# One more fp32 product pair split into two halves in a DLRM tower, with its low half made by GpSimd

## The edit

In layer 1, the native pair of g = 3 is split as well, so that layer 1 has four native pairs where it had five; both pairs of g = 3 are now split. VectorE writes its product to zb (now two buffers) in place of zf, ScalarE rounds it, and GpSimd makes its low half between its gathers. TensorE runs the three passes of this pair last in layer 1, and those of g = 1 ahead of g = 3, where they ran ahead of g = 4. The second layer-0 product goes from GpSimd to VectorE, which makes it right after the first, ahead of layer 2. GpSimd adds up the row numbers of its gathers earlier (three chunks at the start, the others a chunk ahead), and the stretches of gathers between the low halves are cut anew (2, 3 and 5 where they were 3 and 7). w1_sb has one more group of tiles, which lengthens the load of the split weights of layer 1 by a fifth. The ring of native product buffers gets a fixed list of slots, since a chunk now has nine of them.

```diff
-BY_POOL = {1: (1,), 2: (1, 3)}
-POOLS = sum(len(g) for g in BY_POOL.values())
-SPLITS = 2 * NG1 - POOLS
+FLOATS = {1: (0, 1, 2, 4), 2: (0, 1, 2, 3, 4)}
+BY_DVE = {1: (0, 2, 3, 4), 2: (0, 2, 4)}
+BY_POOL = {1: (1, 3), 2: (1, 3)}
+EXTRA = (1, 3)
+ZB_RING = 2
+NATIVES, SPLITS, POOLS = (sum(len(g) for g in kind.values()) for kind in (FLOATS, BY_DVE, BY_POOL))
+ZF_SLOTS = (0, 1, 2, 3) * 3 + (0, 1, 2) * 2
...
+        rows_first = sb("rows_first", [P, 3, NG], I32)
...
-        zb = sb("zb", [P, H, CN])
+        hl0 = sb("hl0", [R0, T0, 2, CN], F32R)
+        zb = sb("zb", [P, ZB_RING, H, CN])
...
-        w1_sb = sb("w1_sb", [P, 2, NG1, H, L], F32R)
+        w1_sb = sb("w1_sb", [P, 2, NG1 + 1, H, L], F32R)
...
+        def zb_slot(layer, g):
+            return zb[:, listed(BY_POOL, layer, g) % ZB_RING]
+
+        def zf_place(layer, q, g):
+
+            return q * NATIVES + listed(FLOATS, layer, g)
+
+        def zf_reuse(place):
+
+            back = 1
+            while ZF_SLOTS[place - back] != ZF_SLOTS[place]:
+                back += 1
+            return min(back, C_RING)
...
+            def make_rows(i, q):
+
+                if not known(i, 1):
+
+                    pool.wait_ge(gathered[q], i * (NG * 16))
+                pool.tensor_tensor(rows_sb[:, q, :], ids_sb[:, bass.ds((i * 2 + q) * NG, NG)],
+                                   bases_sb[:], ALU.add).then_inc(rows_ready, 1)
+
             def begin_gather(i, q):
                 if not known(i, 0):
                     pool.wait_ge(xT_written[q], i * (3 * 16))
-                pool.tensor_tensor(rows_sb[:, q, :], ids_sb[:, bass.ds((i * 2 + q) * NG, NG)],
-                                   bases_sb[:], ALU.add).then_inc(rows_ready, 1)
-                pool.wait_ge(rows_ready, i * 2 + (q + 1))
                 pool.sem_inc(gathers_begun, 1)
-            def gather(q, gathers):
+                pool.wait_ge(rows_ready, 1 if known(i * 2 + q, 0, 1, 2) else i * 2 + (q - 1))
+                pool.sem_inc(gathers_begun, 1)
+
+            def gather(q, gathers, rows=None):
+                rows = rows_sb[:, q, :] if rows is None else rows
                 for g in gathers:
                     n = min(P, (F - GF * g) * CB)
                     pool.indirect_dma_start(
                         out=emb[0:n, q, g, :], out_offset=None, in_=table,
-                        in_offset=bass.IndirectOffsetOnAxis(ap=rows_sb[0:n, q, g:g + 1], axis=0),
+                        in_offset=bass.IndirectOffsetOnAxis(ap=rows[0:n, g:g + 1], axis=0),
                     ).then_inc(gathered[q], 16)
             def product(c, k):
@@ -421,18 +452,24 @@
                 if not (known(c, 1) and k < 2):
                     pool.wait_ge(lo0_made, (c - 1) * K0 + (k - 1))
+                if k == 2:
+
+                    pool.wait_ge(z0_made, c * (K0 - 1) + 1)
...
+            pool.tensor_tensor(rows_first[:], ids_sb[:, 0:3 * NG].rearrange("p (c g) -> p c g", g=NG),
+                               bases_sb[:].unsqueeze(1).to_broadcast([P, 3, NG]), ALU.add).then_inc(rows_ready, 1)
             for c in range(3):
                 begin_gather(c // 2, c % 2)
-                gather(c % 2, range(NG))
+                gather(c % 2, range(NG), rows_first[:, c, :])
+            make_rows(1, 1)
...
                         rest0(pool, 1, 0)
+                        rest_b(1, 0, 3)
                         product(1, 2)
                         begin_gather(1, 1)
                         gather(1, range(NG))
+                        make_rows(2, 0)
...
                     if gathers:
                         begin_gather(i + 1 + q, 1 - q)
-                        gather(1 - q, range(0, 3))
+                        gather(1 - q, range(0, 2))
                     if not known(c, 1):
                         rest_b(1, c, 1)
                     if gathers:
-                        gather(1 - q, range(3, NG))
-                    if known(c, 1):
-
-                        product(3, 1)
-                        rest_b(2, 1, 1)
-                        rest0(pool, 3, 0)
-                        product(3, 2)
-                        rest_b(2, 1, 3)
-                        rest0(pool, 3, 1)
-                    else:
-                        if not last:
-                            product(c + 2, 1)
-                            rest0(pool, c + 2, 0)
-                        rest_b(2, c, 1)
-                        if not last:
-                            product(c + 2, 2)
-                            rest0(pool, c + 2, 1)
-                        rest_b(2, c, 3)
+                        gather(1 - q, range(2, 5))
+                    rest_b(1, c, 3)
+                    if gathers:
+                        gather(1 - q, range(5, NG))
+                        if not known(c, CHUNKS - 4):
+                            make_rows(i + 2, q)
+                    if not last:
+                        rest0(pool, c + 2, 0)
+                    rest_b(2, c, 1)
+                    if not last:
+                        product(c + 2, 2)
+                        rest0(pool, c + 2, 1)
+                    rest_b(2, c, 3)
...
             def float_products(layer, c, q, g):
-                dve.wait_ge(zf_free, group(layer, c, g) + 1)
-                products(zf[:, next(zf_slots)], layer, c, q, g, 1 - split_half(g), zf_made)
+                place = zf_place(layer, q, g)
+                dve.wait_ge(zf_free, group(layer, c, g) + 1 + C_RING - zf_reuse(place))
+                products(zf[:, ZF_SLOTS[place]], layer, c, q, g, 1 - split_half(g), zf_made)
+
+            def pool_products(layer, c, q, g):
+                at = pool_group(layer, c, g)
+                if not known(at, 0, 1):
+
+                    dve.wait_ge(lob_made, at - 1)
+                half = 1 - split_half(g) if (layer, g) == EXTRA else split_half(g)
+                products(zb_slot(layer, g), layer, c, q, g, half, zb_made)
             def split_products(layer, c, q, g):
...
-                    if layer == 2 and g == NG1 - 1:
+                    last = layer == 2 and g == NG1 - 1
+                    if g in FLOATS[layer] and not last:
+                        float_products(layer, c, q, g)
+                    if g in BY_DVE[layer]:
                         split_products(layer, c, q, g)
+                    if g in BY_POOL[layer]:
+                        pool_products(layer, c, q, g)
+                    if last:
                         float_products(layer, c, q, g)
-                    else:
-                        float_products(layer, c, q, g)
-                        split_products(layer, c, q, g)
                     if waiting is not None:
-                        group_rest(layer, c, waiting, 0 if g in BY_POOL[layer] else 1)
+                        group_rest(layer, c, waiting, 1 if g in BY_DVE[layer] else 0)
                         waiting = None
-                    if g not in BY_POOL[layer]:
+                    if g in BY_DVE[layer]:
                         waiting = g
                 group_rest(layer, c, waiting, 0)
...
-                            dve.wait_ge(lo0_made, c * K0 + 3)
+                            dve.wait_ge(lo0_made, (c + 1) * K0)
                             dve.wait_ge(x0_loaded, (c + 3) * ((1 + T0) * 16))
                             product0(dve, 0, z0[:, 0])
+                            product0(dve, 1, z0[:, 1])
...
+                    place = NG1 if (layer, g) == EXTRA and parts is hlb else g
                     for u in range(H):
                         if g == NG1 - 1 and u == H - 1 and part_w:
                             continue
-                        mm = pe.matmul(bank[:], w[:, part_w, g, u, :], parts[:, part_z, u, :],
+                        mm = pe.matmul(bank[:], w[:, part_w, place, u, :], parts[:, part_z, u, :],
                                        start=False, stop=(stop and u == H - 1))
                     return mm
...
-                    if g == (NG1 - 1 if layer == 1 else 3):
+                    if g == 3:
                         pool_passes(1)
-                    pe.wait_ge(zf_made, group(layer, c, g) + 1)
-                    slot = next(zf_slots)
-                    for u in range(H):
-                        mm = pe.matmul(bank[:], wf[:, g, u, :], zf[:, slot, u, :],
-                                       start=(g == 0 and u == 0), stop=False)
-                    mm.then_inc(zf_free, 1)
-                    if g not in BY_POOL[layer]:
+                    if g in FLOATS[layer]:
+
+                        pe.wait_ge(zf_made, group(layer, c, g) + 1)
+                        for u in range(H):
+                            mm = pe.matmul(bank[:], wf[:, g, u, :], zf[:, ZF_SLOTS[zf_place(layer, q, g)], u, :],
+                                           start=(g == 0 and u == 0), stop=False)
+                        mm.then_inc(zf_free, 1)
+                    if g in BY_DVE[layer]:
                         pe.wait_ge(hi_made, split_group(layer, c, g) + 1)
```

(77 more changed lines are left out.)

## The computation

```python
e = jnp.stack([tbl_0[ids[:, 0]], ..., tbl_38[ids[:, 38]]], axis=1)      # [512, 39, 16]
def _cin(x, Ws, bs):
    F0 = x.shape[1]; h = x; outs = []
    for i, (W, b) in enumerate(zip(Ws, bs)):
        Wr = W.reshape(F0, h.shape[1], W.shape[-1])
        z = jnp.einsum('bfd,bgd->bfgd', x, h)
        cur = jax.nn.relu(jnp.einsum('bfgd,fgl->bld', z, Wr) + b[None, :, None])
        if i != len(Ws) - 1:
            h = cur[:, :64]; direct = cur[:, 64:]
        else:
            direct = cur
        outs.append(direct)
    return jnp.concatenate(outs, axis=1).sum(-1)                        # [512, 256]
h = jnp.concatenate([_cin(e, Ws, bs), dense_ctx], axis=1)
h = jnp.maximum(h @ W_top1 + b_top1, 0.0)
h = jnp.maximum(h @ W_top2 + b_top2, 0.0)
y = h @ W_top3
```

## The kernel as it stood

| what | value |
|---|---|
| time, median of 3 (lowest to highest) | 647.99 us (645.98 to 648.03) |
| profiled execution: its own time / span in the profile | 647.63 / 645.8 us |
| mean granted TensorE clock | 0.984 |
| TensorE matmul busy | 602.6 us, 93% |
| VectorE busy | 543.7 us, 84% |
| ScalarE busy | 300.2 us, 46% |
| GpSimd busy | 494.4 us, 77% |
| mean DMA rate over the span | 193 GB/s |
| a GpSimd layer-0 product of 117x1024, 200 to 560 us | 2452 ns |

### Its profile

How to read it: one execution, slowest core, us unless ns; L and a number is a source line. 1 busy time by engine, 2 the same in 40 slices (tenths; PEclk the granted TensorE clock), 3 DMA queues, 4 the chain that set the end, 5 groups by cost and what they waited for, 6 DMA issues and landing times.

```text
span 645.8 us, 7691 instructions
## 1 busy us (share of the span) xinstructions
PE 602.6 (93%) x1949; PEld 368.9 (57%) x1949; DVE 543.7 (84%) x495; ACT 300.2 (46%) x347; POOL 494.4 (77%) x331
## 2 busy tenths in 40 slices
PE   0665999999999999999999999999999999999998
PEld 0222655556565666666566656566666666665553
DVE  0443987997989899998999899989999899989882
ACT  0312454544545463635455454536364554544433
POOL 6765798998989897989889898989898974902120
PEclk9985999999999999999999999999999999999999
DMA  7679598896977869696969889796969596947500
GB/s 229 153 183 259 171 258 228 193 243 151 241 209 207 248 162 259 149 249 156 261 143 247 203 206 245 169 255 156 258 150 251 155 251 177 214 112 178 147 1 0
DMA packets 101717, 124.75 MB, mean 193 GB/s; under 512 B 41531, under 2 KB 44475, under 8 KB 101446
## 3 DMA queue, kind: packets, MB, share of 16 engines
q1 hardware_dynamic: 96582, 123.29, 73.0%
q0 software_dynamic: 5120, 1.29, 1.8%
HBM read 121.55 MB, written 2.98 MB: 193 GB/s over the span
## 4 chain that ended last, share of the span: by engine, by line
PE 75%; POOL 14%; issue 4%; DMA 2%; SPq 2%; DVE 1%; ACT 1%; POOLq 0%; ACTq 0%
PE acc L709 35%; PE acc L685 28%; PE acc L670 10%; POOL emb L412 7%; POOL hl L257 3%; POOL z L249 3%; POOL hlb L430 2%; DMA xrep<-xT 1%; PE zs L781 1%; SPq L320 1%; DMA emb<-table,rows_sb 1%; SPq L342 1%; PE zs L729 1%; DVE zs L507 1%; DVE zf L507 1%
## 5 line engine op out<-in xcount | busy, mean ns | idle before, releaser
L685 PE MATMUL acc<-hl,w_sb 128*128 128x512 f32 x640 | 237.7, 493 | 1.7 <-ACT hl L829 1.7
L507 DVE TENSOR_TENSOR zf<-xrep,h 128x1024 f32<-128x1024 f32 x160 | 194.2, 1214 | 48.1 <-ACT h L799 30.7
L412 POOL DMA_INDIRECT emb<-table,rows_sb x160 | 165.3, 1033 | 55.4 <-issue 41.4
L829 ACT CAST hl<-zs 128x1024 fp32r<-128x1024 f32 x112 | 113.6, 1014 | 175.8 <-DVE zs L507 134.8
L685 PEld LDWEIGHTS acc<-hl,w_sb 128*128 128x128 f32 x640 | 121.3, 190 | 95.4 <-issue 63.7
L709 PE MATMUL acc<-zf,w1f_sb 128*128 128x512 f32 x320 | 155.7, 610 | 13.8 <-DVE zf L507 13.8
L430 POOL TENSOR_TENSOR hlb<-zb,hlb 128x1024 fp32r<-128x1024 f32 x48 | 114.1, 2377 | 53.6 <-ACT hlb L822 53.4
L709 PE MATMUL acc<-zf,w2f_sb 128*128 128x512 f32 x320 | 151.0, 594 | 1.7 <-DVE zf L507 1.5
L535 DVE TENSOR_TENSOR hl<-zs,hl 128x1024 fp32r<-128x1024 f32 x112 | 136.6, 1220 | 8.5 <-ACT hl L829 8.2
L507 DVE TENSOR_TENSOR zs<-xrep,h 128x1024 f32<-128x1024 f32 x112 | 136.9, 1222 | 0.0
L257 POOL TENSOR_TENSOR hl<-z,hl 117x1024 fp32r<-117x1024 f32 (+1 forms) x57 | 120.6, 2119 | 3.0 <-ACT hl L811 2.8
(11 more groups left out here) (41 smaller groups left out, 147.2 us busy)
## 6 DMA issues: line engine op xcount, KB each, us to landing
xrep<-xT SPq DMA_DIRECT2D x304, 256.0 KB, 5.2
xb<-xT SPq DMA_DIRECT2D x112, 234.0 KB
xrep<-xT SPq DMA_DIRECT2D x32, 128.0 KB
xa<-xT SPq DMA_DIRECT2D x16, 234.0 KB
emb<-table,rows_sb POOLq DMA_INDIRECT x160, 5.2
xT<-emb SPq DMA_DIRECT2D x16, 72.0 KB, 2.3
pre_dram<-xrep SPq DMA_DIRECT2D x1, 1024.0 KB, 6.5
xrep<-pre_dram SPq DMA_DIRECT2D x1, 1024.0 KB, 9.4
```

Of the source, the lines that this page charges most:

```text
L412: pool.indirect_dma_start(out=emb[0:n, q, g, :], out_offset=None, in_=table, in_offset=bass.IndirectOffsetOnAxis(ap=rows_sb[0:n, q, g:g + ...
L507: dve.tensor_tensor(dst, in0, h_of[layer][:].unsqueeze(1).to_broadcast([P, H, CN]), ALU.mult).then_inc(made, 1)
L685: mm = pe.matmul(bank[:], w[:, part_w, g, u, :], parts[:, part_z, u, :], start=False, stop=(stop and u == H - 1))
L829: act.copy(hl[:, made[0] % HL_RING, 0], zs[:, made[0] % 2]).then_inc(hi_made, 1)
```

## Forecast, written ahead of the run

TensorE was taken to bound the steady state; 0.33 us saved in each of 16 chunks gives 5.3 us, less about 1 us for the start, weight load and late moments: 643.6 us, range 640.5 to 649.0 us.

## Measured

The edit hardly moved the run time (+0.36%).

The changed kernel takes 650.37 us (median; 647.73 to 654.28), against 647.98 us (645.98 to 649.61) for the kernel before on the same chip: a ratio of 1.0036, 95% interval 1.0023 to 1.0049. It is slower, by 0.4%. The profiled execution took 650.69 us, with a span of 648.9 us.

What follows compares the result with a forecast made beforehand.

Steps and rivals of the forecast that it cites:

- the start: First chunks: the start, the longer weight load and moments when VectorE or GpSimd comes late together cost about 1 us.
- GpSimd's account: GpSimd trades a product of 2.45 us for a low half of 2.38 us, staying a few us below the chunk.
- the price of a low half: On GpSimd, a low half was counted at 2.38 us.
- The longer load of weights: Before layer 1 at the start: the longer weight load shares a loss of about 1 us with the start and late moments.
- Steady chunks: TensorE, each steady chunk: the pair gets 0.33 us cheaper, 35.39 to 35.06 us; 16 chunks give 5.3 us.
- VectorE's wait for h: VectorE, layer 1: the added layer-0 product, 1.1 to 1.2 us, fills the 1.6 us a chunk of waiting for h.
- VectorE's slack: VectorE, steady chunk: 34.3 us of work plus 0.7 us of waiting make 35.0, nearly no slack beside TensorE's 35.06.
- The way to the other side: End of layer 1: passes wait for GpSimd, VectorE keeps half its 1.6 us wait; chunk 35.8 us, kernel about 653 us.

## Review

### Why the prediction was wrong

The forecast was 643.6 us; 650.37 us was measured, on the other side of the kernel before (647.98 us).

**Main cause.** In chunk 0 GpSimd gets the new low half, 2.37 us of work and 2.54 us of waiting, ahead of ten gathers, and gives up only some 1 us of adding up row numbers for it; it is 4 us late from there on, and TensorE waits for its low halves, 2.06 us in layer 2 of chunk 0 (0.41 us in the kernel before) and 3.50 us in layer 1 of chunk 1 (none). With that one low half of chunk 0 made by VectorE, the kernel took 646.26 us, 4.1 us less than the changed kernel. The kernel before, with 4.85 us of extra work for GpSimd at the same place and nothing else changed, took 651.57 us, 3.9 us more than unaltered. Of the 5.0 us that the profile of the changed kernel loses in the start, 2.45 us are waiting: TensorE stands idle there for 7.94 us (83.85 us with 75.91 of matmuls) against 5.49 in the kernel before (78.86 with 73.37). The rest is matmuls that run longer, at a lower granted clock behind the waits, an estimated 3.3 us (worked out in the last section), less the 0.7 us that two cheaper chunks save.

**The step that failed: the start.** The prediction gave 1 us to the start, the longer weight load and late moments together. In the profiles the stretch from layer 0 of chunk 1 to that of chunk 3 lost 5.0 us, while the twelve chunks behind it gained 2.8 us. The step had three errors: GpSimd's account, the price of a low half, and a term for the lower clock behind a wait, which it did not have at all. It read GpSimd's account from the steady chunks, where a product of 2.45 us goes and a low half of 2.38 us comes; but the diff adds the low half to chunk 0 and leaves every product of GpSimd there. And it took the cost of a low half as its duration, without the wait: ScalarE may write the high half into hlb only when TensorE has read the one before, for hlb has one buffer though zb has two; its cast began at 66.64 us, after 2.12 us of waiting for TensorE. GpSimd works in order, and stood there for 2.54 us.

The trace of the kernel before could have warned of it. GpSimd has room in a steady chunk (301.23 us of 344), but none in the start: the chain of waits that ended last runs from 62.67 to 145.94 us on GpSimd alone, on its work and the issue of its gathers, and only then passes to TensorE (start, us, what):

```profile
62.67 2.39 POOL hl L257
65.13 2.40 POOL z L249
...
143.51 2.39 POOL hlb L430
145.94 1.67 PE acc L685 x6
```

The new low half of chunk 0 was put into this chain.

**The longer load of weights.** It was feared and left nothing behind: TensorE begins layer 1 of chunk 0 at 41.94 us, against 39.82 us in the kernel before, but both then wait for a load of xrep, and the third native pair begins at 59.65 us against 59.47. Whether the longer load caused the 2.1 us was not tested.

**Steady chunks, right in the main.** Splitting the fifth native pair was to make a chunk 35.06 us long, from 1.72 us for a native pair and 0.231 us for a split matmul; 35.09 us was measured in the chunk at 333 us. The mean of twelve is 35.15 us, so that they gained 2.8 us where 0.33 us each would be 4.0. The second layer-0 product was to fill VectorE's wait for h; that wait fell from 16.1 to 1.9 us in 360 us.

**VectorE's slack, right.** Nearly no slack was foretold, and with none a late load of x0 lengthens the chunk at once. In the changed kernel's profile this cost little: with all but the first two loads of x0 left out from chunk 2 on, the mean chunk is 35.11 us instead of 35.15. With two repairs at once (VectorE makes the low half of chunk 0, and GpSimd that of chunk 1 behind two gathers, not five), VectorE waited in the profiled execution (650.87 us, 3.6 us above its median) 8.4 us for x0 in 390 us, and the mean chunk was 35.49 us, longer than the 35.39 us of the kernel before.

**The way to the other side that was named, wrong.** It was that layer 1 now ends in passes that wait for GpSimd, so that VectorE keeps half of its wait for h in every chunk. VectorE's wait is gone in the steady chunks; TensorE's passes at the end of layer 1 wait for GpSimd in chunk 1 alone (3.50 us), where the low half stands behind five gathers. Put behind two gathers, with chunk 0 left late, it gave 2.5 us back (647.89 us). The 653 us of this way do not follow from its chunk of 35.8 us either: 0.41 us more in 16 chunks make about 654.6 us.

**What stays open.** The two repairs do not add: together they gave 647.23 us, no better than the first alone (646.26 us), which had already brought the wait in chunk 1 from 3.50 to 0.91 us. In the profile of both the start waits for loads (10.2 us on VectorE) and hardly for GpSimd; with the low half on VectorE and the loads of x0 left out, the start waits for GpSimd in chunk 1 (5.66 us) and hardly for loads. Two chains end close together there. Both repairs with the loads left out was not run, nor was it found why x0 comes late in some executions, or why the kernel with the first repair stays 2.7 us above the forecast.

### What to carry to other kernels

A schedule written out by hand for the first iterations is a kernel of its own: go through its order engine by engine, and ask which engine holds the chain of waits there, and what it gives up for what it gets, before a steady saving is multiplied by the number of iterations. For an engine that works in order, a new operation costs its wait as well as its duration, and everything behind it moves by the sum; here a single buffer at its output decided that wait. A gain of 0.3 us a chunk needs more than ten chunks to pay for one stall of 4 us.

### What the runs showed of the hardware

The stalls of the changed kernel cost more than their length, by the lower granted clock behind them. After the wait of 2.06 us, six matmuls on hlb took 2.80 us where the six at 106.13 us of the same profile took 1.53 us; the granted clock was 0.58 of full speed from 88.90 to 93.00 us and 0.63 from 118.69 to 123.00 us, after the wait of 3.50 us, a mix of the two levels, 1.2 and 2.4 GHz. As an estimate from these rows, the two stretches lost 4.10 x 0.42 + 4.31 x 0.37 = 3.3 us beside the waits. In the kernel before, a wait of 1.60 us for GpSimd left the next six matmuls at 1.67 us. The Trainium skill ("TensorE: Matmul & The Clock Gate", What's actually happening) says that the throttled clock is the default and that activity releases it; the trace agrees in that the clock was low behind the two idle stretches and full again further on.

A low half costs GpSimd 2.38 us and VectorE 1.22 us, so the move to VectorE in chunk 0 took half the time of the work that it freed GpSimd of. The Trainium skill ("GPSIMD Engine Reference", Elementwise — side-by-side cycle accounting) has GpSimd slower by 1.96 times for an add of two tensors; the traces agree, 2383 / 1220 = 1.95 for this subtraction.
